# Attended values of two attentions computed with the values as weights, in four column groups, and transposed back tile by tile

### What is the reference?

```python
def _L1_xattn_ref(query, kv_source, w_q, w_k, w_v, w_o):
    q = (query @ w_q.T).reshape(B, T_q, N_HEADS, HEAD_DIM)
    k = (kv_source @ w_k.T).reshape(B, T_kv, N_HEADS, HEAD_DIM)
    v = (kv_source @ w_v.T).reshape(B, T_kv, N_HEADS, HEAD_DIM)
    attn = jax.nn.softmax(jnp.einsum('bqhd,bkhd->bhqk', q, k) * scale, axis=-1)
    out = jnp.einsum('bhqk,bkhd->bqhd', attn, v).reshape(B, T_q, D_MODEL)
    return out @ w_o.T
# L2 is the same with a mask added to the scores ahead of the softmax
x = x + jnp.tanh(g_xattn[1]) * _L1_xattn_ref(_layernorm(x), ctx_1024, ...)
x = x + jnp.tanh(g_ffn[1]) * _L1_ffn_ref(_layernorm(x), ...)   # mixture of 16 experts, "layer 3"
x = x + jnp.tanh(g_xattn[2]) * _L2_xattn_ref(_layernorm(x), ctx_1024, mask, ...)
```

### What was edited?

The product of values is turned round. The values (32 columns: the 18 of two heads and 14 more that are not used) are the weights, and the 128 x 128 transposed probabilities move. The four blocks of a unit write to partitions 0, 32, 64 and 96 of the same 128 columns in PSUM, each in its own column group of the array. The result has features on partitions, so after the two units of a tile ScalarE copies 128 x 256 to on-chip memory (`values_out`, one step later), TensorE transposes it in two blocks (`values_transpose`), and VectorE normalises from there, now with one reciprocal and two products over every other head. The turns of projection, residual and layer norm move one step later, and the rounding of expert weights is cut into five pieces at steps 5, 7, 9, 11 and 13; GpSimd waits for all five.

```diff
@@ -126,7 +126,8 @@
         w1place, w1hi = twice("w1_high", [P, E0 * HID0 + SH0])
         kblk4 = w1place[:, 0:B * H * KEYS].rearrange("p (b n) -> p b n", b=B)
         kblk = {2: sb("kblk2", [P, B, H * KEYS]), 4: kblk4}
-        v18 = {2: sb("v18_2", [P, B, H * (D + 1)]), 4: sb("v18_4", [P, B, H * (D + 1)])}
+        pairs18 = {s: sb(f"v18_{s}", [P, B * H * (D + 1) + 16]) for s in (2, 4)}
+        v18 = {s: a[:, 0:B * H * (D + 1)].rearrange("p (b n) -> p b n", b=B) for s, a in pairs18.items()}
         A6 = kblk[2]
         VO6 = kblk4.rearrange("p b (k c) -> p b k c", c=C)
         kT6 = kT
@@ -147,6 +148,7 @@
         GG = sb("gates_tok", [P, 4, 2 * E0])
         gT = sb("gateT", [P, B * T], F32R)
         gT3 = gT
+        U = kvb[:].rearrange("p b n -> p (b n)")[:, 0:2 * T].rearrange("p (k n) -> p k n", k=2)
 
 
         rows32 = sb("rows32", [P, E1], F32R)
@@ -223,7 +225,7 @@
         load = {pk: sem("load_" + pk) for pk in list(PACKS) + list(LATER) + ["mixw", "gqa"]}
         load_ints = sem("load_ints")
         stored = sem("stored")
-        names = """consts half_set gain_set spread_set rows_set ints_cast dve_step pool_step
+        names = """un_set unT_mm consts half_set gain_set spread_set rows_set ints_cast dve_step pool_step
             ln_var ln_rstd ln_h ln_T hT hT_hi hT_lo w_hi w_lo h_hi h_lo out_ready resid
             k0_mm k0_sub k0_exp k0_soft kv0_mm kvb_set q0_mm q0_sub q0_exp q0_soft q0T_mm q0T_set kvo_mm
             kT_mm kT_set kblk_set v_mm v18_set sim_sq sim_mm sim_ss sim_pw sim_set sg_exp
@@ -252,12 +254,13 @@
 
         MAIN, SIDE = slice(0, 2 * P), slice(2 * P, 4 * P)
 
-        TURN_O, TURN_P, TURN_R, TURN_N, TURN_T = 10, 12, 12, 13, 16
+        TURN_O, TURN_P, TURN_R, TURN_N, TURN_T = 11, 13, 13, 14, 17
+        TURN_U, W3 = 6, [5, 7, 9, 11, 13]
         STEPS24 = UNITS - 4 + TURN_T + 1
         GT1 = [0, 1]
         UNITS3 = 2 * E1
 
-        SETUP6, AT6 = 19, [20, 21, 23, 25]
+        SETUP6, AT6 = 20, [21, 22, 24, 26]
         ABANK6, VBANK6 = [(4, 5), (2, 3)], [6, 5, 6, 5]
         VO_FIRST, VO_LOOP = 8, [2, 3, 4, 5, 6, 7, 18, 20]
         EARLY7 = [18, 19, 20]
@@ -422,7 +425,7 @@
             pool.wait_ge(sig["sim_ss"], 1)
             tt(siminv[:], simss[:], half_neg[:], ALU.pow).then_inc(sig["sim_pw"], 1)
 
-            pool.wait_ge(sig["w3_hi"], 1)
+            pool.wait_ge(sig["w3_hi"], len(W3))
             tt(qkv3lo, w("qkv3"), qkv3hi.bitcast(F32), ALU.subtract).then_inc(sig["w3_lo"], 1)
             def norms3(p):
                 pool.wait_ge(sig["ss_set"], p + 1)
@@ -750,6 +753,13 @@
                     m = tr(bank(ubank(s, u))[:, i * P:(i + 1) * P], S[:, u % 6, i * P:(i + 1) * P], ident)
                 m.then_inc(sig["PT_mm"], 1)
 
+            def values_transpose(s, t):
+
+                pe.wait_ge(sig["un_set"], s // 4 * NT + t + 1)
+                for q in range(2):
+                    m = tr(bank(2 + t % 2)[:, T + q * P:T + (q + 1) * P], U[:, t % 2, q * P:(q + 1) * P], ident)
+                m.then_inc(sig["unT_mm"], 1)
+
             def attention(s):
                 k = s // 4
                 lag = LAG[s]
@@ -763,6 +773,8 @@
                             pe.wait_ge(sig["kblk_set"], k * B + i // 4 + 1)
                             pe.wait_ge(sig["q_set"], k * B + i // 4 + 1)
                         unit_scores(s, i)
+                    if i >= TURN_U and i % 2 == 0 and (i - TURN_U) // 2 < NT:
+                        values_transpose(s, (i - TURN_U) // 2)
                     if lag <= i < UNITS + lag:
                         unit_transpose(s, i - lag)
                     if lag + 1 <= i < UNITS + lag + 1:
@@ -776,14 +788,14 @@
 
                             pe.wait_ge(sig["pv_out"], k * NT + t - 1)
                         for c in range(4):
-                            a = (4 * q + c) * 18
-                            m = mm(bank(2 + t % 2)[:, a:a + 18], PT[:, u % 4, c * P:(c + 1) * P],
-                                   v18[s][:, t // 2, a:a + 18], start=True, stop=True)
+                            a = (t // 2 * 8 + 4 * q + c) * 18
+                            m = mm(PS[32 * c:32 * (c + 1), 2 + t % 2, q * P:(q + 1) * P], pairs18[s][:, a:a + 32],
+                                   PT[:, u % 4, c * P:(c + 1) * P], start=True, stop=True)
                         m.then_inc(sig["pv_mm"], 1)
                     b = due(i, TURN_T)
                     if b is not None and (s == 4 or b < 2):
                         ln_T(s + 1, b)
-                    if i == UNITS + lag + 3:
+                    if i == UNITS + lag + 4:
                         logits(s + 1, 0)
                         m = logits(s + 1, 1)
                         if s == 2:
@@ -1222,6 +1234,13 @@
                     act.wait_ge(sig["a3_mm"], t - 1)
                 copy(PT3[:, t % 2, 0:ks], PS[:, TBANK3, 0:ks]).then_inc(sig["PT3_set"], 1)
 
+            def values_out(s, t):
+                n = s // 4 * NT + t
+                act.wait_ge(sig["pv_mm"], UBASE[s] + 2 * t + 2)
+                if t >= 2:
+                    act.wait_ge(sig["unT_mm"], n - 1)
+                copy(U[:, t % 2, :], PS[:, 2 + t % 2, 0:T]).then_inc(sig["un_set"], 1)
+
             def units(s):
                 lag = LAG[s]
                 for i in range(STEPS24 if s < 6 else UNITS + lag + 1):
@@ -1231,6 +1250,8 @@
                         q_out(s, 2 + LATE_Q[s].index(i))
                     if lag <= i < UNITS + lag:
                         unit_out(s, i - lag)
+                    if s < 6 and i >= TURN_U - 1 and i % 2 and (i - TURN_U + 1) // 2 < NT:
+                        values_out(s, (i - TURN_U + 1) // 2)
                     b = due(i, TURN_T)
                     if s < 6 and b is not None and (s == 4 or b < 2):
                         ln_out(s + 1, b)
@@ -1243,10 +1264,12 @@
                         a6_out(AT6.index(i))
                     if s == 6 and due(i, lag + 8) is not None:
                         ln_out(7, due(i, lag + 8))
-                    if s == 2 and i == 8:
-
-                        act.wait_ge(load["mixw"], 16)
-                        copy(qkv3hi, w("qkv3")).then_inc(sig["w3_hi"], 1)
+                    if s == 2 and i in W3:
+                        if i == W3[0]:
+                            act.wait_ge(load["mixw"], 16)
+                        n = (E1 * 3 + 1) * D1
+                        a = slice(W3.index(i) * n // len(W3), (W3.index(i) + 1) * n // len(W3))
+                        copy(qkv3hi[:, a], w("qkv3")[:, a]).then_inc(sig["w3_hi"], 1)
                     if s == 6 and i > UNITS + 1:
                         silu7(2 * (i - UNITS - 2))
                         silu7(2 * (i - UNITS - 2) + 1)
@@ -1519,7 +1542,7 @@
             def values18(s):
                 k = s // 4
                 dve.wait_ge(sig["v_mm"], k + 1)
-                o = v18[s][:].rearrange("p b (k j d) -> p (b k) j d", j=2, d=D + 1)
+                o = v18[s].rearrange("p b (k j d) -> p (b k) j d", j=2, d=D + 1)
                 i = PS[:, 5 if s == 2 else 0, :].rearrange("p (k j d) -> p k j d", j=2, d=D)
                 for j in range(2):
                     m = ts(o[:, :, j, 0:D], i[:, :, j, :], w("parity")[:, j:j + 1], None, ALU.mult)
@@ -1666,10 +1689,15 @@
 
             def normalise(s, t):
                 k = s // 4
-                dve.wait_ge(sig["pv_mm"], UBASE[s] + 2 * t + 2)
-                pv = heads(PS[:, 2 + t % 2, 0:H * (D + 1)], D + 1)
-                link(rcp(rden[:, t % 2, :], pv[:, :, D]))
-                tt(heads(O[:, t, :]), pv[:, :, 0:D], over(rden[:, t % 2, :], D), ALU.mult).then_inc(sig["pv_out"], 1)
+                dve.wait_ge(sig["unT_mm"], k * NT + t + 1)
+                pv = PS[:, 2 + t % 2, T:2 * T].rearrange("p (c n) -> p c n", n=32)
+                r = rden[:, t % 2, :].rearrange("p (c j) -> p c j", j=2)
+                o = O[:, t, :].rearrange("p (c j d) -> p c j d", j=2, d=D)
+                link(rcp(r, pv[:, :, D:2 * D + 2:D + 1]))
+                for j in range(2):
+                    a = j * (D + 1)
+                    m = tt(o[:, :, j, :], pv[:, :, a:a + D], over(r[:, :, j], D), ALU.mult)
+                m.then_inc(sig["pv_out"], 1)
 
             def unit_front(s, u):
                 v = UBASE[s] + u
@@ -1709,8 +1737,8 @@
                         ln_norm(2, i)
                     if s == 2 and i == UNITS - 2:
                         setup_mix_end()
-                    if lag <= i < UNITS + lag and (i - lag) % 2:
-                        normalise(s, (i - lag) // 2)
+                    if TURN_U < i <= TURN_U + 2 * NT and (i - TURN_U) % 2:
+                        normalise(s, (i - TURN_U) // 2)
                     if due(i, TURN_N) is not None:
                         ln_norm(s + 1, due(i, TURN_N))
                         if s == 2 and due(i, TURN_N) == 1:
@@ -1945,6 +1973,8 @@
             nc.vector.memset(vv[:, :, C:C + 1], 1.0)
             nc.vector.memset(topin[:, :, 0:2], BIG)
```

(2 more changed lines are left out.)

### What does the profiler show before the change?

One profiled execution on the slowest core, in us unless ns is written; L12 is line 12 of the kernel. 1 busy time (PEld: TensorE's weight loads), 2 busy tenths in 40 slices (PEclk: granted clock), 3 DMA queues, 4 the chain that ended last, 5 costly groups with the idle time before them and its releaser, 6 DMA issues.

```text
span 528.5 us, 7022 instructions
## 1 busy us (share of the span) xinstructions
PE 450.3 (85%) x2368; PEld 355.6 (67%) x2368; DVE 328.9 (62%) x844; ACT 241.3 (46%) x508; POOL 241.3 (46%) x197
## 2 busy tenths in 40 slices
PE   2766699999999879964989897888998899778797
PEld 1556468888778647753867675866785489646696
DVE  5677776554664286876564467777774800699943
ACT  1464555567676637522234332105545368244441
POOL 2396756778777631312557458214441000234420
PEclk9978799999999989965789899999999999989989
DMA  8500000000000090000000000020000000000001
GB/s 353 227 1 0 0 2 1 2 0 2 0 2 0 20 421 40 1 2 0 0 1 2 0 2 0 1 108 3 1 0 2 0 1 1 0 1 1 1 0 41
DMA packets 2195, 16.39 MB, mean 31 GB/s; under 512 B 368, under 2 KB 1008, under 8 KB 1264
## 3 DMA queue, kind: packets, MB, share of 16 engines
q1 hardware_dynamic: 2160, 15.94, 7.5%
HBM read 15.42 MB, written 0.52 MB: 30 GB/s over the span
## 4 chain that ended last, share of the span: by engine, by line
PE 43%; DVE 24%; POOL 20%; issue 9%; ACT 3%; DMA 1%; POOLq 0%; DVEq 0%; ACTq 0%
POOL rounded_scores L417 11%; POOL rounded_probsT L417 6%; PE banks L743 5%; PE banks L780 3%; PE banks L750 3%; PE banks L882 3%; DVE ln_h L1469 3%; PE banks L883 2%; PE banks L884 2%; PE banks L940 2%; DVE ln_stats L1453 2%; DVE smax L1690 2%; PE banks L991 2%; PE banks L1101 2%; PE banks L999 2%
## 5 line engine op out<-in xcount | busy, mean ns | idle before, releaser
L370 POOL TENSOR_TENSOR ln_rstd<-ln_var_eps,half_neg 128x2 f32<-128x2 f32 x32 | 22.6, 706 | 134.1 <-DVE ln_var_eps L1458 133.9
L1640 DVE TENSOR_TENSOR scores<-region,banks 128x512 f32<-128x512 f32 x64 | 43.8, 687 | 48.4 <-POOL rounded_scores L417 23.5
L417 POOL TENSOR_TENSOR rounded_scores<-scores,rounded_probsT 128x512 fp32r<-128x512 f32 x43 | 56.1, 1305 | 17.4 <-ACT rounded_probsT L1331 17.4
L1324 ACT ACTIVATE region<-banks 128x512 f32<-128x512 f32 x68 | 40.6, 598 | 37.6 <-PE banks L674 33.1
L1258 ACT ACTIVATE scores<-scores 128x512 f32<-128x512 f32 x48 | 30.3, 631 | 52.4 <-DVE scores L1691 29.7
L750 PEld LDWEIGHTS banks<-in_first,scores 128*128 128x128 f32 x192 | 24.5, 148 | 34.0 <-issue 16.2
L1331 ACT CAST rounded_probsT<-scores 128x512 fp32r<-128x512 f32 x64 | 39.3, 614 | 7.3 <-DVE scores L1640 6.6
L1360 ACT CAST rounded_probsT<-scores 128x512 fp32r<-128x512 f32 x32 | 19.8, 619 | 44.4 <-PE banks L884 27.7
L750 PE MATMUL banks<-in_first,scores 128*128 128x128 f32 x192 | 31.1, 287 | 9.3 <-ACT scores L1258 5.5
L1487 DVE SCALAR_TENSOR_TENSOR in_first<-banks,tanh_gain,in_first 128x256 f32<-128x256 f32 x32 | 15.2, 474 | 37.7 <-PE banks L1022 29.2
L442 POOL TENSOR_TENSOR rounded_scores<-scores,rounded_probsT 128x512 fp32r<-128x512 f32 x21 | 27.0, 1286 | 19.4 <-ACT rounded_probsT L1360 19.4
(11 more groups left out here) (291 smaller groups left out, 1215.7 us busy)
## 6 DMA issues: line engine op xcount, KB each, us to landing
in_moe0a<-p_moe0a SPq DMA_DIRECT2D x1, 2176.0 KB, 12.1
in_moe0b<-p_moe0b SPq DMA_DIRECT2D x1, 2176.0 KB, 16.8
w_high<-p_mixw SPq DMA_DIRECT2D x1, 2080.0 KB, 7.8
in_moe0a<-p_moe2a SPq DMA_DIRECT2D x1, 2048.0 KB, 12.3
in_moe0b<-p_moe2b SPq DMA_DIRECT2D x1, 2048.0 KB, 17.5
w_high<-p_gqa SPq DMA_DIRECT2D x1, 1408.0 KB, 5.7
in_first<-p_first SPq DMA_DIRECT2D x1, 1228.0 KB, 5.4
in_attn<-p_attn SPq DMA_DIRECT2D x1, 993.0 KB, 7.4
```

The lines of the kernel that those rows point to most:

```text
L417: tt(Hlo[i % 3], mid[:, i % 2, :], Hhi[i % 3].bitcast(F32), ALU.subtract).then_inc(sig["h_lo"], 1)
L1324: A(H1[:, i % 2, :], PS[:, 6 + i % 2, :], ACT.Gelu_apprx_tanh).then_inc(sig["h1"], 1)
L1640: tt(Hg[:, i % 2, :], H1[:, i % 2, :], PS[:, 4 + i % 2, :], ALU.mult).then_inc(sig["hg"], 1)
```

### How long did it take before?

| what | value |
|---|---|
| time, 3 runs | 535.68, 529.69, 535.64 us; median 535.64 us |
| profiled execution | 530.3 us, its span 528.5 us, mean granted clock 0.932 |
| TensorE busy | 450.3 us (85% of the span), weight loads 355.6 us |
| VectorE / ScalarE / GpSimd busy | 328.9 / 241.3 / 241.3 us |
| attention 2, attention 4 | about 190 to 233 us, about 355 to 398 us |
| matmuls of values (L780), both attentions | 31.2 us busy, 256 passes, 192 ns for a weight load of 128 x 128 |
| VectorE in attention 2, one instruction | smax 128x512 0.69 us, scores 128x512 0.69 us, rden 0.25 us |
| ScalarE in attention 2, one instruction | exponential 128x512 0.63 us, copy 128x512 0.58 us, copy 128x256 0.37 us |

### Faster or slower?

Change in run time: +3.8%.

The changed kernel took 553.89 us (median of 4 runs, 553.43 to 555.73) against 535.14 us for the kernel before. The ratio is 1.0381, with a 95% interval of 1.0328 to 1.0434: slower. The profiled execution took 553.6 us, its span 551.7 us, so it is 23.2 us longer than the span before. That is more than the 18.8 us between the medians, as the profiled execution of the kernel before, 530.3 us, was one of its shorter ones. TensorE's busy time hardly changed (450.3 to 451.1 us), nor did VectorE's (328.9 to 334.7 us). The time came as waiting.

What follows compares the result with a forecast made beforehand. TensorE was taken to bound each attention's first 10 to 12 steps, then VectorE and layer norm. Saving 3.5 to 9.5 us, less 1 to 3 us VectorE stall and under 1 us per attention end, netted 6 us: 529.5 us, range 522 to 537.

Steps and rivals of the forecast that it cites:

- VectorE may stand still for 1 to 3 us: Attention 2: rounding ends near step 13, so GpSimd's 6.85 us low part stands ahead of the inverse root, stalling VectorE.
- Whether passes of different column groups overlap: Turned product of values on TensorE: no row showed this; overlap would cut the eight passes from 0.80 us.
- the prediction's two cases: Turned product: next group overlaps only the second pass, 0.55 us; or all four groups run side by side, 0.22 us.
- The feared slower way: Turned product: column groups don't overlap, 0.88 + 0.11 against 0.80 us, 6 us more in 32 units, 541.5 us.
- the transposes: TensorE, after the turned product: transposing back adds two passes a tile, 0.11 us a step.
- 0.14 to 0.40 us less in some 12 steps: TensorE-bound early steps of two attentions: this saving in each step, 3.5 to 9.5 us in all.
- the later end of each attention: End of each attention: the added copy and transposes lengthen it by under 1 us.

### Why was the prediction wrong?

It forecast 6 us less, and the kernel became 18.8 us slower (535.1 to 553.9 us, ratio 1.0381).

**The main cause was missed.** The prediction weighed each engine's work in a step and left out in which step the division stands; it put TensorE's wait for the division at nothing. Before, VectorE divided tile t in step 2t+6, and TensorE wanted that tile's PSUM bank again in step 2t+7 for tile t+2. The change needs a copy and a transpose ahead of the division and puts it in step 2t+7, behind VectorE's maximum and subtraction of the scores of step 2t+7, which TensorE writes at the start of that step. TensorE's values in step 2t+7 still want the bank. So the slack of one step became a loop through TensorE's scores, 1.4 us of VectorE's work on them, the division, and back. TensorE stood idle for 24.1 us in ten waits for the division, where it had stood 1.3 us, and a pair of steps went from 4.38 to 5.70 us. (The longest of these waits, 7.6 us, belongs to the second cause, below.) With only the division put ahead of the scores' work, and no arithmetic changed, the kernel took 541.4 us instead of 553.9 and a pair of steps 3.92 us: 12.5 us of the 18.8 are the place of the division. The kernel before, with only its division put one step later, went from 534 to 562 us, more than these waits alone were expected to cost.

**"VectorE may stand still for 1 to 3 us" behind the late low part: right mechanism, too small.** The prediction saw that GpSimd's 6.8 us would now stand ahead of the inverse root. With the rounding alone back at step 8 the kernel took 547.1 us, 6.8 us less. The traces place 2.5 us of that in attention 2; the rest lies in stretches with the same instructions and a higher granted clock (0.94 against 0.90 in layer 3), and its cause stays open. The part the prediction didn't see is that VectorE was stopped already ahead of the inverse root, in an addition of 128x2 elements that took 4.28 us instead of 0.17 and ended with GpSimd's instruction. The Trainium skill's page "SBUF — State Buffer", section "Who interferes with whom", says that VectorE and GpSimd share a port pair which the one that issues first holds for its whole instruction, and that `tensor_scalar`, the form of this addition, can need it. The trace agrees (4.28 us here, 6.06 us with the division first); VectorE's statistics just ahead of the addition ran beside the same GpSimd instruction and took 0.49 us for two, as elsewhere. With GpSimd's low part in five pieces of 1.52 us and the division first, the addition took 0.77 us and the kernel 535.1 us.

**"Whether passes of different column groups overlap": they do.** Eight passes of 128 columns took 0.36 us, between the 0.22 and 0.55 us of the prediction's two cases; in a row, at the 0.11 us of a transpose, they would have taken 0.88 us. The feared slower way, groups that don't overlap, did not occur. Of the 0.44 us saved, two terms are given back: the transposes, 0.22 us a tile as expected, and the scores that follow, which the prediction put at nothing. Those take 1.06 us behind a product in column groups, 0.95 us behind the old product and 0.86 us behind other full-width work. The Trainium skill's page "TensorEngine Tiling (Array Packing)", section "Key Properties", says that a change of tiling mode drains TensorE; the 0.11 us more in the scores fits that, and no run isolates it.

**"0.14 to 0.40 us less in some 12 steps": right a step, but not kept.** With the division first a step was 0.23 us shorter (4.38 to 3.92 us a pair). With the division first and the rounding back in one instruction at step 8 the kernel still took 533.9 us against 534.3, a ratio of 1.002 (0.998 to 1.006). The chains of that kernel and of the one before show where it went. Attention 2, from its first scores to the gates of layer 3, took 60.5 us against 58.4 before, and attention 4, to the first experts, 45.9 against 45.2. So in the profiled executions, spans 528.2 and 528.5 us, the attentions became 2.8 us longer, and the two drew level because layer 3, whose instructions are the same, was 3.6 us shorter at a granted clock of 0.94 against 0.89. In attention 4, the first residual came 32.4 us after the first scores (350.53 to 382.88 us), before 31.7 us (351.81 to 383.54 us): the change moves projection and residual one step later, and a step of nearly 2 us is about what ten shorter steps save. From there on VectorE and the layer norm carry the chain, 13.5 us against 13.4. In attention 2 the faster TensorE also waits 1.4 us for ScalarE, which is held by the 2.81 us rounding. The prediction counted the later end of each attention as under 1 us. By the estimate of ten steps of 0.23 us saved in each, 4.4 us were given back in attention 2 and 3.0 in attention 4; the steps saved were right in size, and this term was not.

### What carries over to other kernels?

Before an operation is moved to another step, write down for each engine what stands ahead of it in that step and who waits for it in the same step. If the waiter's own output of that step is among what stands ahead, the pipeline has closed into a loop, however much slack each engine's sum of work shows. Putting the freeing operation first within its step can open the loop again without any other change: here it took off 12.5 us. And when a long GpSimd instruction moves in time, look for the small VectorE instructions that it will newly stand beside, and cut it into pieces. Last, compare the stretches that a change touches, and not only the whole time: here two attentions that became 2.8 us longer were hidden by a third stretch at a higher clock.

### What did the runs show of the hardware?

- A float32 product of 128 x 32 weights with 128 moving columns in each of four column groups, two passes each, took 0.36 us for all eight passes at full granted clock. Weight loads of 128 x 32 took 0.11 us, of 128 x 128 0.19 us.
- A VectorE instruction on 128 x 2 elements lasted 6.06 us beside a GpSimd instruction of 6.80 us that had begun 0.77 us earlier, and ended with it. In the changed kernel two VectorE instructions of batch statistics on 128 x 128 elements ran beside the GpSimd instruction of 6.81 us and took 0.49 us together, as elsewhere.
- Full-width scores directly behind column groups took 1.06 us in the chain, against 0.95 us behind full-width products of 18 columns.
